# Attention groups, layer norm parts and transposes re-spaced in a fused recurrent-block kernel on eight cores

### What does this kernel compute?

```python
xn = layernorm(x)                                  # x: (4, 4096, 2048) f32
# attention among the 32 channels of one token, elementwise in the 64 features
qkv = einsum('nlck,cki->nlci', xn.reshape(N, L, 32, 64), Wqkv) + bqkv
q, k, v = split(qkv, 3)
scores = einsum('nlcd,nled->nldce', q, k) / 8
ctx = einsum('nldcm,nlcd->nldm', softmax(scores), v).transpose(0, 1, 3, 2)
s = einsum('nlck,ko->nlco', ctx, Wout) + bout      # -> (N, L, 2048)
# feed-forward with int8 weights, 2048 -> 8192 -> 2048
fuse = silu((xn @ w_gate) * s_gate) * ((xn @ w_up) * s_up)
y = x + s * silu((fuse @ w_down) * s_down)
```

### What does the change do?

The first 16 weight blocks (12 before) are used with token tile 0 alone, and MB moves from 24 to 28, so that 92 instead of 88 blocks are loaded. The layer norm parts of tile 1 are 40 steps apart (29 before), those of tiles 2 and 3 are 50 apart (40 before). The four transposes of a part are 10 steps apart for tile 1 and 12 for tiles 2 and 3 (7 before). Groups start every 26 steps until step 640, every 22 until step 4096 and every 23.2 after; before they started every 22.3 steps until step 4096 and every 23.7 after. The QKV chunks of tiles 1 to 3 begin at step 640 (576 before).

```diff
--- before.py
+++ after.py
@@ -72,8 +72,8 @@
 
 
 
-NBH = 12
-MB = 24
+NBH = 16
+MB = 28
 SPAN_A = [(m, (m, 0)) for m in range(NBH)]
 SPAN_B = [(NBH + i, (NBH + i, tt)) for i in range(MB - NBH) for tt in (0, 1)]
 SPAN_C = [(MB + i, (NBH + i, tt)) for i in range(MB - NBH) for tt in (2, 3)]
@@ -98,13 +98,22 @@
 WGU_END = [max(u for u in range(NU) if wgu_of(u) == k) for k in range(N_WGU)]
 
 G0 = 60
-R1 = 22.3
-R2 = 23.7
-NG1 = int((NU * STEPS - G0) / R1)
+PITCH = [(0, 26.0), (640, 22.0), (4096, 23.2)]
+
+
+def bases():
+    out, S = [], float(G0)
+    for t in range(NG + 8):
+        out.append(int(S))
+        S += [r for a, r in PITCH if a <= S][-1]
+    return out
+
+
+BASE = bases()
 
 
 def base(t):
-    return G0 + int(min(t, NG1) * R1 + max(t - NG1, 0) * R2)
+    return BASE[t]
 
 
 D_EXP = 12
@@ -153,16 +162,19 @@
 
 L_0 = 44
 TR_0 = 32
-TR_D = 7
-L_D = 29
+L_D = 40
 
 
 def ln_step(ti):
     k = ti - 4
-    return L_0 + L_D * k if k < 4 else STEPS * NBH + 12 + 40 * (k - 4)
-
-
-Q_SLOT = 36
+    return L_0 + L_D * k if k < 4 else L_0 + 4 * L_D + 8 + 50 * (k - 4)
+
+
+def tr_step(v):
+    return ln_step(v // 4) + TR_0 + (10 if v < 32 else 12) * (v % 4)
+
+
+Q_SLOT = 40
 N_X = 48
 
 
@@ -188,8 +200,8 @@
 PROJ_T = table(LAST, proj_step, PROJ_AT)
 ZC_T = table(LAST, lambda t: base(t) + D_EXP + 8, range(NG))
 LN_T = table(LAST, lambda ti: ln_step(ti) + 14, range(4, 16))
-TR_T = table(LAST, lambda v: ln_step(v // 4) + TR_0 + TR_D * (v % 4), range(16, 64))
-TRE_T = table(LAST, lambda v: ln_step(v // 4) + TR_0 + 2 + TR_D * (v % 4), range(16, 64))
+TR_T = table(LAST, tr_step, range(16, 64))
+TRE_T = table(LAST, lambda v: tr_step(v) + 2, range(16, 64))
 Q_0 = 4
 Q_RATE = 1.25
 Q_STEP = [int(Q_0 + x / Q_RATE) for x in range(N_X)]
```

### Where does the old version spend its time?

The page is one execution under the profiler, slowest core; times in us unless marked ns, Lnnn a source line. Parts: engine busy times, 40 slices in busy tenths (PEclk is TensorE's granted clock), DMA queues, the critical chain, the costliest instruction groups (busy, mean ns, idle before and its releaser), DMA issues.

```text
span 3050.9 us, 41216 instructions; the slowest of 8 cores (3026.6 to 3050.9 us)
## 1 busy us (share of the span) xinstructions
PE 2946.0 (97%) x14784; PEld 1334.2 (44%) x14784; DVE 2700.9 (89%) x2594; ACT 2152.0 (71%) x2129; POOL 412.6 (14%) x608
## 2 busy tenths in 40 slices
PE   5899999999999999999999999999999999998998
PEld 2344444444444444444444444444444444443443
DVE  4799999999899999999999999999997998997922
ACT  4799888888888888888888878875444544454421
POOL 0011111101010101011101110112221221221220
PEclk9999999999999999999999999999999999999999
DMA  7666566555465555554444454578899899879775
GB/s 230 224 179 183 134 169 174 155 132 163 108 159 132 141 143 136 129 130 115 115 113 128 110 129 114 131 211 266 242 271 307 242 279 299 259 227 314 213 214 198
DMA packets 227752, 558.04 MB, mean 183 GB/s; under 512 B 18016, under 2 KB 110176, under 8 KB 212064
## 3 DMA queue, kind: packets, MB, share of 16 engines
q0 software_dynamic: 86688, 362.34, 44.7%
q1 hardware_dynamic: 140144, 192.97, 19.9%
q10 hardware_dynamic: 720, 0.10, 0.0%
HBM read 225.05 MB, written 83.89 MB: 101 GB/s over the span
## 4 chain that ended last, share of the span: by engine, by line
PE 57%; DVE 20%; issue 10%; DMA 7%; ACT 4%; SPq 0%; DVEq 0%; POOL 0%; ACTq 0%; POOLq 0%
PE pb L1069 20%; PE pb L1033 16%; PE pb L1035 16%; DVE E_b L900 6%; DVE E_b L833 4%; DVE z L854 3%; PE pb L1103 3%; DMA E_b<-E_b 2%; DMA y_fm<-fin 2%; DVE z L860 2%; DMA fin<-s_d 2%; ACT E_b L656 2%; PE pb L1083 1%; DVE gs L757 1%; PE pb L1026 1%
## 5 line engine op out<-in xcount | busy, mean ns | idle before, releaser
L1033 PE MATMUL pb<-xn,wring 128*128 128x512 bf16 x4096 | 1562.7, 382 | 1.2 <-DVE xn L736 0.9
L1035 PE MATMUL pb<-xn,wring 128*128 128x512 bf16 x4096 | 1561.1, 381 | 0.0
L656 ACT ACTIVATE E_b<-E_b 128x4096 bf16<-128x4096 bf16 x256 | 924.1, 3610 | 53.3 <-DVE E_b L842 52.8
L833 DVE TENSOR_TENSOR E_b<-qkv 128x4096 bf16<-128x4096 bf16 x256 | 585.1, 2286 | 54.9 <-PE pb L1103 54.6
L1033 PEld LDWEIGHTS pb<-xn,wring 128*128 128x128 bf16 x4096 | 402.4, 98 | 492.7 <-issue 53.1
L1035 PEld LDWEIGHTS pb<-xn,wring 128*128 128x128 bf16 x4096 | 402.6, 98 | 450.0 <-issue 9.6
L842 DVE TENSOR_TENSOR E_b<-E_b,smax 128x4096 bf16<-128x4096 bf16 x256 | 585.0, 2285 | 0.1
L900 DVE TENSOR_TENSOR E_b<-E_b,u_b 128x4096 bf16<-128x4096 bf16 x256 | 584.9, 2285 | 0.1
L1069 PE MATMUL pb<-xn,wring 128*128 128x512 bf16 x2320 | 522.5, 382 | 0.0
L1069 PE MATMUL pb<-xn,wqkv_b 128*128 128x512 bf16 x1776 | 402.6, 382 | 4.3 <-ACT gs L632 2.8
L1185 POOL DMA_DIRECT2D E_b<-E_b x256 | 225.6, 881 | 1282.7 <-DVE E_b L900 1216.6
(11 more groups left out here) (67 smaller groups left out, 1642.0 us busy)
## 6 DMA issues: line engine op xcount, KB each, us to landing
E_b<-E_b POOLq DMA_DIRECT2D x256, 512.0 KB, 5.7
wring<-wgu_pk POOLq DMA_DIRECT2D x88, 1024.0 KB, 5.2
wring<-wd_pk POOLq DMA_DIRECT2D x145, 512.0 KB, 5.3
wqkv_b<-wd_pk POOLq DMA_DIRECT2D x111, 512.0 KB, 5.5
fuse_d<-gs SPq DMA_DIRECT2D x128, 256.0 KB, 2.1
xn<-fuse_d SPq DMA_DIRECT2D x16, 2048.0 KB, 11.7
qkv_d<-fin SPq DMA_DIRECT2D x48, 512.0 KB, 3.7
qkv<-qkv_d SPq DMA_DIRECT2D x64, 256.0 KB, 4.8
```

The lines of the kernel that those rows point to most:

```text
L656: e.activation(ev, ev, AF.Exp)._wait_ge(v_msub, t + 1).then_inc(a_exp, 1)
L833: e.tensor_tensor(ev, q4, k4, ALU.mult).then_inc(v_S, 1)
L1033: e.matmul(pb[2 * (u % 2)][:, 0:TT], wring[:, w + c * 128:w + (c + 1) * 128], rv, start=(c == 0), stop=(c == CH - 1))
L1035: o = e.matmul(pb[2 * (u % 2) + 1][:, 0:TT], wring[:, w + (CH + c) * 128:w + (CH + c + 1) * 128], rv, start=(c == 0), stop=(c == CH - 1))
```

### How fast was the old version?

| | before |
|---|---|
| median of 3 runs | 3061.69 us |
| profiled execution | 3052.44 us |
| its span, slowest of 8 cores (range) | 3050.9 us (3026.6 to 3050.9) |
| TensorE busy | 2946.0 us, 97% |
| VectorE busy | 2700.9 us, 89% |
| ScalarE busy | 2152.0 us, 71% |
| gate and up weight block, issue to landing | 88 loads of 1024.0 KB, median 5.2 us |
| half-adding DMA of a group, issue to landing | 256 of 512.0 KB, median 5.7 us |
| granted TensorE clock of the cores, of full speed | 0.989 to 0.994 |

### Faster or slower?

Change in run time: +0.7%.

The changed kernel is slower: its time is 1.007 times that of the kernel before, with an interval of 1.0050 to 1.0091, so about 3083 us against 3061.7; the two timings behind it are 3078.4 and 3083.7 us. In some executions of every kernel here the cores of one die, or of both, show a lower granted clock and take longer, as cores 4 to 7 do in the changed kernel's profile (0.88 to 0.89 of full speed), so ratios and means leave such timings and cores out; of that profile cores 0 to 3 are read, with spans of 3048.7 to 3070.1 us.

The account below looks back on a forecast made before the run. TensorE was taken to set the pace through most of the run, and after the change from 100 to 350 us too. The terms 17 + 2 - 4 = 15 us took 3061.7 to 3047 us, range 3032 to 3062.

Parts of the forecast that it names:

- 17 us from the transposes: Before 420 us, transposes wait 21.8 us for ScalarE to evict their shared bank; about 17 us expected back.
- 2 us from the clock: In the stretch from 100 to 350 us, granted clock 0.93 from 300 to 350; 2 us expected back.
- the price: In the middle, VectorE's lag at pitch 22 makes projections wait longer for added halves: 4 us more on 21.8.
- the sum: Whole kernel: 17 + 2 - 4 = 15 us gained, from 3061.7 to 3047 us.
- as forecast: From 100 to 350 us, VectorE's 48.77 of 50 us, scaled by 22.3/26, becomes about 42, so TensorE bounds it.
- the pitch of 22 costs 4 us on the projections: In the middle, projections wait for added halves when VectorE lags; 4 us more on 21.8 us in 8 waits.
- the 492: From 1500 to 2000 us, pitch 22 raises VectorE's busy time from 485.59 to about 492 of 500 us.
- the sixteen weight blocks used with one token tile cost no wait: Single-unit weight blocks: a load lands in 5.2 us, a unit takes at least 6.3, so no weight wait expected.
- the middle only costs: About 3.7 groups leave the first 640 steps; the middle was given only a price, 4 us.
- The strongest way to slower: VectorE saturated at pitch 22; some 155 groups slip 0.15 us each, 23 us against 15 gained; slower's chance 0.10.

Follow-up runs that it names:

- the layout alone: The changed kernel with the pitches of before (22.3, then 23.7 from step 4096): 0.9971 (0.9918 to 1.0024) of the kernel before.

### Why was the prediction wrong?

The prediction was 3047 us with a range to 3062, for a gain of 17 us from the transposes and 2 us from the clock less 4 us in the middle. The kernel came out at about 3083 us. The step that failed most is the price: put at 4 us, for projections in the middle alone, it measured 10.0 us in the last stretch of gate and up and 19.4 us in the down projection, to which the sum gave no term. The gain failed too: instead of 19 us the first 640 steps gave 4.6, with another 4.8 up to step 1600.

**The main cause** of the slower time is the new pitch of the groups, 22 and then 23.2 steps, and two thirds of the loss (19.4 of the 30.2 us lost, against 9.4 gained elsewhere) fall in the down projection. The new pitches alone, in the kernel before, took 1.0077 times its time (1.0038 to 1.0117); the rest of the change alone 0.9971 (0.9918 to 1.0024), not told apart from no change. In the down projection the new places of the groups put three loads of the next 64 tokens' K values (two before the change) behind output traffic in SyncE's in-order queue. They were issued 14 to 19 us late, VectorE stood 27.4 us for them instead of 11.8, and TensorE's wait for VectorE's sums rose from 3.4 to 13.2 us. It is the queue and not the transfer that made them late: with the K values issued by ScalarE at the old step, they landed 1.3 to 10.0 us after it, at least 10 us before VectorE came to them. With the K values loaded some 30 us earlier the changed kernel's down projection fell from 996.5 to 980.8 us, and that of the kernel before did not fall (977.1 and 982.1); the whole went from 1.007 to 1.0022 times the kernel before (0.9993 to 1.0051).

**That most of the transposes' 21.8 us would come back.** The prediction expected 17 us of TensorE's 21.8 us wait for the transposes' bank to go. This step failed: 18.1 us stayed. Slower groups did free VectorE there (42.67 us busy in 50 instead of 48.77, as forecast), but the transposes wait for ScalarE, whose load I did not place in time. Steps 192 to 640 gained 12.2 us, but 0 to 192 lost 7.6. On one core of each kernel the wait fell from 12.1 to 5.0 us between 190 and 420 us, and rose from 9.7 to 13.2 us between 100 and 190. ScalarE on core 2 of the changed kernel, from 104 to 122 us:

```profile
108.46 0.69 ACT L627 ACTIVATE gs<-pb,sg_c 128x512 bf16<-128x512 f32 x1 [2.81 <-PE pb L1047]
...
109.74 1.28 ACT L634 ACT_TABLE_LOAD   x1
111.03 1.06 ACT L634 ACTIVATE gs<-gs 128x1024 bf16<-128x1024 bf16 x1
112.11 1.28 ACT L668 ACT_TABLE_LOAD   x1
113.40 3.62 ACT L668 ACTIVATE E_b<-E_b 128x4096 bf16<-128x4096 bf16 x1
...
117.80 2.09 ACT L582 ACTIVATE fin<-E_b,nb,rstd 128x2048 bf16<-128x2048 f32 x1
119.80 0.58 ACT L608 ACTIVATE xn<-pb 128x512 bf16<-128x512 f32 x1
```

By the new spacing three pieces of ScalarE's work stand at step 98: the exponential of the group that starts at step 86, a norm, and the eviction of the transpose at step 96. The eviction is the last of them and starts at 119.80 us, behind 10 us of work from 109.74 us on. The next transpose waited 7.13 us:

```profile
120.52 0.59 PE L1021 MATMUL pb<-ident,fin 128*128 128x128 bf16 x4 [7.13 <-ACT xn L608]
120.90 0.64 PE L1045 MATMUL pb<-xn,wring 128*128 128x512 bf16 x1
121.33 0.64 PE L1047 MATMUL pb<-xn,wring 128*128 128x512 bf16 x1
121.75 0.63 PE L1045 MATMUL pb<-xn,wring 128*128 128x512 bf16 x1
122.18 0.63 PE L1047 MATMUL pb<-xn,wring 128*128 128x512 bf16 x1
```

This meeting needs both halves of the change. It is not the whole loss of the first 192 steps: the new pitches alone lost 5.4 us there and the rest alone 2.1.

**That the clock would give 2 us back.** After that wait the matmuls start 0.43 us apart, at the lower of the clock's two levels (1.2 GHz) instead of 0.215 at the upper (2.4 GHz). In the first 192 steps TensorE was at the lower level for 27 to 31 us on the four cores of the changed kernel, and for 17.5 us in the mean (10 to 27) on the eight of the kernel before. From step 192 to 640 it was there for 0 to 3.4 us instead of 6.8. While TensorE works at that level half of the time is lost, since matmuls start 0.43 us apart and not 0.215. It worked at it for 19.0 us instead of 10.7 in the first stretch and for 1.4 instead of 6.3 in the second (means of the cores). By an estimate from these figures the clock gave back some 2.5 us where the prediction looked, and took some 4 us before. The Trainium skill's page TensorE: Matmul & The Clock Gate (section "Wait — 56ns, not 53.3ns?") has 426.7 and 215.7 ns between starts at 512 columns; the trace agrees with both.

**That the pitch of 22 costs 4 us on the projections.** The direction was right and the size wrong, in two places. From step 2435 to 4096, where no QKV chunks slow TensorE down, the loss was 10.0 us: VectorE ended its last pass over a group 1.6 to 2.7 us after its place instead of 0.8 or less (means of eight groups, one core, without the first and last eight), and TensorE's sums waited for it. Putting 22.3 back in the changed kernel restored 778.3 us there. From 1500 to 2000 us VectorE was busy for 485.24 us and for 485.59 before, though its groups stood closer: it had no more to give, and the 492 that I had worked out were never reached. The 19.4 us of the down projection I had not looked for at all: no term was for it, and nothing was asked of what stands ahead of VectorE's loads in the issuing queue.

**That the sixteen weight blocks used with one token tile cost no wait.** Nearly: the wait for weights up to 420 us is 2.2 to 2.9 us, one or two waits on each of four cores.

**That the middle only costs.** It also gained, by what nothing in the sum foresaw: steps 640 to 1600 took 4.8 us less, since at a pitch of 22 the QKV chunks' wait for ScalarE's evictions, 5.6 us before, was 0.6. It came as well with 22 alone in the kernel before (5.7 us), and not with the layout alone.

**The strongest way to slower** was put at 3070 us: VectorE saturated at a pitch of 22, and a slip of 0.15 us in each of some 155 groups, 23 us in all. The mechanism was there, at under half the size: 10.0 us over the 75 or so groups from step 2435 to 4096 (0.13 us each), and 0.8 us from step 1600 to 2435. That the kernel came out slower was mostly not its doing, since the larger part of the loss was in the down projection, so it came as near as it did by luck.

A pitch of 23.6 after step 4096, with the rest as changed, won nothing back for the same reason: VectorE's wait for the K loads was 34.6 us, TensorE's for its sums 20.3, and the down projection took 1013.2 us, 12 of them from its late end. What stays open: what else makes TensorE wait for VectorE's sums, since with pitches of 22.3 and 23.0 VectorE waited only 15.2 us for K but TensorE still 14.1 us for the sums, and the down projection took 1014.9 us; why K values loaded earlier cost the kernel before 5.0 us in the down projection; and the 4 us between TensorE's waits for sums and added halves (9.8 and 5.7 us more than before) and the 19.4 us.

### What carries over to other kernels?

When groups of work are moved on a static schedule, look at every in-order queue that serves them, and above all at the one that issues their loads: list what stands ahead of each load at its new place and what that waits for. A load that a busy engine needs should go ahead of output traffic, or be issued as soon as its room is free, on a semaphore of its own, so that its lateness doesn't depend on where the pitch puts it. And an engine at 97%, as VectorE is here from 1500 to 2000 us, has no slack to repay work that was moved out of the head: the 0.3 steps saved on each group cost 10 us in the stage where nothing else slowed TensorE down.

### What did the runs show of the hardware?

While the results of the next token tile are loaded (four loads of 2048 KB), the half-adding DMA of a group took 6 to 25 us from the end of VectorE's last pass to its landing, and 6 in 10 or more of them over 10 us, in the kernel before and in the changed one alike. Measured the same way, the median of all groups of a core is 5.9 to 6.4 us. So what a late group costs depends on whether it falls beside these loads. The longest wait of the changed kernel for added halves, on three of the four cores, is at step 4608, with 7.8 to 8.9 us. The kernel before waits up to 3.1 us at the like place, step 4626: its DMA took as long (17.0 us against 17.2 on core 0), but VectorE's last pass ended 4.3 us ahead of its place instead of 2.7 us behind it.
